# Depthwise convolution taps folded into the X projection of a Mamba block

**Profile.** One profiled execution on the slowest core, in us unless ns is written; L12 is line 12 of the kernel. 1 busy time (PEld: TensorE's weight loads), 2 busy tenths in 40 slices (PEclk: granted clock), 3 DMA queues, 4 the chain that ended last, 5 costly groups with the idle time before them and its releaser, 6 DMA issues. The chain is left out here.

```text
span 6849.6 us, 51417 instructions
## 1 busy us (share of the span) xinstructions
PE 4912.0 (72%) x12674; PEld 1601.4 (23%) x12674; DVE 5459.5 (80%) x6068; ACT 4148.1 (61%) x7116; POOL 3388.8 (49%) x2532
## 2 busy tenths in 40 slices
PE   3567777777777776777777777767777777777678
PEld 0122222222222222222222222222222222222223
DVE  5887887788788787878878877788788788878883
ACT  4566556666666665666666665656666666656554
POOL 3554545554555544545445454455554454554451
PEclk7678788888888887888878888888888888888889
DMA  5766666666766666766666666666666666666671
GB/s 164 195 176 178 176 177 186 179 173 174 192 184 184 180 172 165 196 174 178 177 171 184 178 180 173 173 178 188 181 180 172 175 184 184 183 174 172 170 196 35
DMA packets 365843, 1200.31 MB, mean 175 GB/s; under 512 B 69040, under 2 KB 70096, under 8 KB 365288
## 3 DMA queue, kind: packets, MB, share of 16 engines
q1 hardware_dynamic: 365544, 1197.03, 64.3%
HBM read 1112.87 MB, written 83.89 MB: 175 GB/s over the span
## 5 line engine op out<-in xcount | busy, mean ns | idle before, releaser
L987 POOL TENSOR_TENSOR dd<-dd,bs 128x512 f32<-128x512 f32 x2048 | 2738.6, 1347 | 2310.7 <-DMA dd<-spill 2306.9
L825 DVE TENSOR_TENSOR_SCAN pa<-pa,state,dd 128x512 f32<-128x512 f32 x2048 | 2587.0, 1278 | 526.4 <-ACT pa L598 469.0
L598 ACT ACTIVATE pa<-dd,small_s 128x512 f32<-128x512 f32 x2048 | 1381.4, 685 | 379.3 <-DMA dd<-spill 349.1
L794 DVE TENSOR_TENSOR hy<-pa,cs 128x1024 f32<-128x1024 f32 x1024 | 1246.1, 1217 | 19.4 <-DVE pa L825 0.5
L389 PE MATMUL ga<-tn_s,w_s 128*128 128x512 f32 x2048 | 1081.4, 668 | 30.1 <-ACT gl L584 20.5
L409 PE MATMUL gd<-hc,w_s 128*128 128x512 f32 x2048 | 1033.4, 638 | 44.3 <-DVE hc L831 44.3
L593 ACT ACTIVATE state<-pa 128x2 f32<-128x2 f32 x1024 | 172.2, 168 | 1012.1 <-DVE hy L794 1011.1
L381 PE MATMUL py<-hy,red_s 128*32 128x512 f32 x4096 | 672.1, 735 | 156.1 <-DVE hy L794 156.1
L409 PEld LDWEIGHTS gd<-hc,w_s 128*128 128x128 f32 x2048 | 396.7, 202 | 654.7 <-issue 585.1
L389 PEld LDWEIGHTS ga<-tn_s,w_s 128*128 128x128 f32 x2048 | 394.6, 206 | 618.5 <-issue 464.4
L1008 POOL TENSOR_TENSOR v<-v,xcs 128x512 f32<-128x512 f32 x128 | 162.2, 1267 | 742.4 <-DVE v L855 742.4
(11 more groups left out here) (135 smaller groups left out, 6147.3 us busy)
## 6 DMA issues: line engine op xcount, KB each, us to landing
dd<-spill SPq DMA_DIRECT2D x2048, 384.0 KB, 5.5
dd<-spill SPq DMA_DIRECT2D x2048, 128.0 KB, 7.2
spill<-v SPq DMA_DIRECT2D x128, 512.0 KB
xn_s<-in_x SPq DMA_DIRECT2D x32, 512.0 KB, 12.1
x_s<-in_x SPq DMA_DIRECT2D x32, 512.0 KB, 10.7
out_y<-fin_s SPq DMA_DIRECT2D x64, 256.0 KB, 5.2
w_s<-in_w SPq DMA_DIRECT2D x2, 2048.0 KB
wf_s<-in_wf SPq DMA_DIRECT2D x1, 256.0 KB
```

The lines of the kernel that those rows point to most:

```text
L598: f(pa[:, u % 4, :], dd[:, u % SLOTS, 0, :], ACT.Exp, scale=col("A", group(u)[2])).then_inc(sem["exp"], 1)
L794: tt(hy[:, at:at + 2, :], pa[:, 2 * j % 4:2 * j % 4 + 2, :], cs[:, c % 2, :].unsqueeze(1).to_broadcast([P, 2, T]), ALU.mult).then_inc(sem[ ...
L825: nc.vector.tensor_tensor_scan(pa[:, u % 4, :], pa[:, u % 4, :], dd[:, u % SLOTS, 1, :], state_at(i % PER_IMAGE, n), ALU.mult, ALU.add).th ...
L987: tt(at, at, bs[:, c % 2, :], ALU.mult).then_inc(sem["bx"], 1)
```

**Starting point.**

| what | value |
|---|---|
| median of 3 runs | 6858.73 us (6857.62 to 6860.14) |
| the profiled execution, its own time | 6851.48 us |
| span of the profiled execution | 6849.6 us |
| mean granted TensorE clock | 0.826 of full speed |
| TensorE matmul busy | 4912.0 us (72%) |
| VectorE busy | 5459.5 us (80%) |
| ScalarE busy | 4148.1 us (61%) |
| GpSimd busy | 3388.8 us (49%) |
| DMA engines, busy share of their time | 64.3% |

**Computes.**

```python
x_norm = layernorm(x_flat, g_norm, b_norm)
# four chunks of 64 channels, each a sequence of 4096 positions
xz = xs @ W_in.T
xc, z = (xz[..., :DI], xz[..., DI:])
xt = jnp.transpose(xc, (0, 2, 1))
xt = lax.conv_general_dilated(xt, W_conv, (1,), [(KC - 1, 0)], feature_group_count=DI)
xc = jax.nn.silu(jnp.transpose(xt + b_conv[None, :, None], (0, 2, 1)))
x_dbl = xc @ W_xproj.T          # then dt, B, C and the scan over 16 states
```

**Change tried.** The input of the projection, `xs`, gets three columns ahead of its 512, which hold the last three positions of the tile before, or zeros at the start of an image. At the start of the kernel VectorE multiplies the X weights with each of the four taps. TensorE then accumulates four matmuls over four shifted windows of `xs`, and ScalarE takes the finished convolution out of PSUM with one operation where there were four. The state column, which the scans start from, also has one slot where there was one for each tile of an image.

```diff
-            to_act(c, "X", [(wx_s[:, cx % 2, :], xs[:, cx // 2, :])])
-            to_act(c, "Z", [(wz_s[:, cx % 2, :], xs[:, cx // 2, :])])
+            to_act(c, "X", [(wx_s[:, k, cx % 2, :], xs[:, cx // 2, k:k + T]) for k in range(KC)])
+            to_act(c, "Z", [(wz_s[:, cx % 2, :], xs_now[:, cx // 2, :])])
...
-            act.wait_ge(*after("conv", i, (c, KC - 2)))
             act.wait_ge(*after("ga_evac", i, (c, "Z")))
             f(ge[:], za[:], ACT.Exp, scale=-1.0).then_inc(sem["neg_exp"], 1)
...
             act.wait_ge(*after("dt", i, c))
-            act.wait_ge(*after("halo", i, (c - 1) % CH, back=1 if c == 0 else 0))
-            f(xh[:, KC - 1:], x_in, ACT.Copy)
-            f(acc, x_in, ACT.Identity, scale=col("conv", KC - 1), bias=col("b_conv"))
-            f(halo_at(j % PER_IMAGE, cx, 1), ga2[ga_bank((c, "X"))][:, T - KC + 1:T], ACT.Copy).then_inc(sem["ga_evac"], 1)
-            f(xh[:, 0:KC - 1], halo_at(j % PER_IMAGE, cx, 0), ACT.Copy).then_inc(sem["halo"], 1)
-            act.wait_ge(*after("dt", i, c))
+            f(acc, x_in, ACT.Identity, bias=col("b_conv")).then_inc(sem["ga_evac"], 1)
             f(zc, full(c, "Z"), ACT.Copy).then_inc(sem["ga_evac"], 1)
...
+        if c == 1 and u == 12 and on(-1, i):
+            act.wait_ge(*after("ga_evac", i, (1, "Z")))
+            edge = zeros[:] if (i + 1) % PER_IMAGE == 0 else xs[:, :, T:]
+            f(xs[:, :, 0:KC - 1], edge, ACT.Copy).then_inc(sem["edge"], 1)
...
+            for k in range(KC):
+                link(tt(wx_s[:, k], wx_once, taps_s[:, k, :].unsqueeze(1).to_broadcast([P, 2, P]), ALU.mult))
...
-            for k in range(KC - 1):
-                if CONV_SLOTS[k] == u:
-                    if k == 0:
-                        dve.wait_ge(*after("halo", i, c))
-                    else:
-                        dve.wait_ge(*after("conv", i, (c, k - 1)))
-                    stt(acc, xh[:, k:k + T], col("conv", k), acc, ALU.mult, ALU.add).then_inc(sem["conv"], 1)
```

More of the change, by code:

```diff
@@ L33 @@
 LATE_SLOTS = [2, 3, 4, 5, 9, 10, 11, 12, 13, 14]
-CONV_SLOTS = [10, 10, 10]
 WEIGH_SLOTS = [3, 4, 5, 6]
@@ L49 @@
 EXP_CAP = 2.0 ** 60
-SMALL = dict(conv=KC, b_conv=1, b_dt=1, D=1, g=KT, b=KT, g1=1, b1=1, b_fc1=2, b_fc2=1, skip=1,
+SMALL = dict(b_conv=1, b_dt=1, D=1, g=KT, b=KT, g1=1, b1=1, b_fc1=2, b_fc2=1, skip=1,
              bn_g=KT, bn_b=KT, bn_mean=KT, bn_var=KT, moe_b1=NE * 2, A_log=UNITS,
              A=UNITS, g_head=KT, bn_s=KT, bn_t=KT, bn_ns=KT, bn_nt=KT, bn_v=KT, one=1, eps=1, head_add=1)
-LOADED = sum(list(SMALL.values())[:17])
+LOADED = sum(list(SMALL.values())[:16])
 COL, _at = {}, 0
@@ L117 @@
     reduced=_four, ga_full=_ga, gd_full=_gd,
-    ga_evac=_ga, exp=_exp, saved=_saved, halo=_prep_in, neg_exp=_prep_in, ln_g=_prep_in, gate=_prep_in,
+    ga_evac=_ga, exp=_exp, saved=_saved, neg_exp=_prep_in, ln_g=_prep_in, gate=_prep_in,
     ln_o=[(0, 1)], gate_o=[(0, 1)], rstd=_pairs, rstd_h=[(0, -1)], rstd_t=[(0, 1)], sp_exp=_prep, sp_ln=_prep,
     yn_aff=_pairs, skip_in=[(0, 0), (1, 0)], tail_sq=[(0, 1)], head_sq=[(0, -1)],
-    xs=[(0, -1)], topk_exp=[(0, 1)], late_gelu=[(e, 1) for e in range(4, 8)],
-    gd_evac=_gd, weighted=[(e, 2) for e in range(4, 8)], scan=_unit, hc_mul=_two, conv=[((c, k), lag) for c, lag in _prep_in for k in range(KC - 1)],
+    edge=[(0, -1)], xs=[(0, -1)], topk_exp=[(0, 1)], late_gelu=[(e, 1) for e in range(4, 8)],
+    gd_evac=_gd, weighted=[(e, 2) for e in range(4, 8)], scan=_unit, hc_mul=_two,
     yd=_shifted, cap=_prep_in, cap_o=[(0, 1)], sp_err=_prep, sp_round=_prep, xc=_prep, sp_sum=_prep, dt=_prep,
@@ L187, in ga_before, with build @@
     return 0
-def build(nc, x, small, wx, wz, wdtl, wdtr, wb, wc, wo, wf1, wf2, wout, w1, w2, b2, router,
+def build(nc, x, small, wx, taps, wz, wdtl, wdtr, wb, wc, wo, wf1, wf2, wout, w1, w2, b2, router,
           mean256, mean64, red, iota, sele, ident, spill, out):
@@ L208, in build @@
         small_s = sb("small_s", [P, NSMALL])
-        wx_s, wz_s = sb("wx_s", [P, 2, P]), sb("wz_s", [P, 2, P])
+        wx_s, wz_s = sb("wx_s", [P, KC, 2, P]), sb("wz_s", [P, 2, P])
         wdtl_s, wdtr_s, wdt_s = sb("wdtl_s", [RK, P]), sb("wdtr_s", [RK, P]), sb("wdt_s", [P, P])
@@ L223, in col @@
             return small_s[:, COL[name] + k:COL[name] + k + n]
-        state = sb("state", [P, (PER_IMAGE + 1) * CH * UNITS])
-        halo = sb("halo", [P, (PER_IMAGE + 1) * CH * (KC - 1)])
-        xn, xs = sb("xn_s", [P, KT, T]), sb("xs_s", [P, KT, T])
+        state = sb("state", [P, N_UNITS + 1])
+        zeros = sb("zeros", [P, KT, KC - 1])
+        xn, xs = sb("xn_s", [P, KT, T]), sb("xs_s", [P, KT, KC - 1 + T])
+        xs_now = xs[:, :, KC - 1:]
         sq2, rs2 = sb("sq2", [P, KT, T]), sb("rs2", [P, T])
-        xh = sb("xh", [P, T + KC - 1])
         za, ge = sb("za", [P, 2, T]), sb("ge", [P, 2, T])
@@ L241, in build @@
         hy = sb("hy", [P, RING, T])
+        taps_s = hy[:, 0, :].rearrange("p (k d) -> p k d", k=KC)
+        wx_once = hy[:, 1, 0:2 * P].rearrange("p (h d) -> p h d", h=2)
         yg = sb("yg_s", [P, 2, T])
@@ L257, in build @@
         py, ga2, gd = bank("py"), [bank(f"ga{k}") for k in range(2)], bank("gd")
-        loads = [(small_s[:, 0:LOADED], small), (wx_s, wx), (wz_s, wz), (wdtl_s, wdtl), (wdtr_s, wdtr),
+        loads = [(small_s[:, 0:LOADED], small), (wx_once, wx), (taps_s, taps), (wz_s, wz), (wdtl_s, wdtl), (wdtr_s, wdtr),
                  (wb_s, wb), (wc_s, wc), (wo_s, wo), (wf1_s, wf1), (wf2_s, wf2), (wout_s, wout), (w1_s, w1),
@@ L551, in _ @@
             act.wait_ge(derived, 1)
-            def halo_at(slot, cn, ahead):
-                start = (slot + ahead) * (CH * (KC - 1)) + cn * (KC - 1)
-                return halo[:, start:start + KC - 1] if isinstance(slot, int) else halo[:, bass.ds(start, KC - 1)]
             def one(i):
@@ L589, in save @@
                 def save(c, j, lag):
-                    start = ((i - lag) % PER_IMAGE + 1) * N_UNITS + c * UNITS + 2 * j
-                    to = state[:, start:start + 2] if isinstance(i, int) else state[:, bass.ds(start, 2)]
+                    start = c * UNITS + 2 * j
+                    to = state[:, start:start + 2]
                     f(to, pa[:, 2 * j % 4:2 * j % 4 + 2, T - 1], ACT.Copy).then_inc(sem["saved"], 1)
@@ L650, in one @@
                             act.wait_ge(*after("xs", i, 0, back=1))
-                            f(skip[:, k, :], xs[:, k, :], ACT.Identity, scale=col("skip"), bias=col("b_fc2")).then_inc(sem["skip_in"], 1)
+                            f(skip[:, k, :], xs_now[:, k, :], ACT.Identity, scale=col("skip"), bias=col("b_fc2")).then_inc(sem["skip_in"], 1)
                         if c == 3 and on(1, i) and u - 1 in LATE_SLOTS:
@@ L702, in one @@
                             affine(c)
+                        if c == 1 and u == 12 and on(-1, i):
+                            act.wait_ge(*after("ga_evac", i, (1, "Z")))
+                            edge = zeros[:] if (i + 1) % PER_IMAGE == 0 else xs[:, :, T:]
+                            f(xs[:, :, 0:KC - 1], edge, ACT.Copy).then_inc(sem["edge"], 1)
                         if c == 1 and u == 13 and on(-1, i):
+                            act.wait_ge(*after("edge", i, 0))
                             act.wait_ge(*after("xn", i, 0))
@@ L706, in one @@
                             for k in range(KT):
-                                ins = f(xs[:, k, :], xn[:, k, :], ACT.Identity, scale=col("g_head", k), bias=col("b", k))
+                                ins = f(xs_now[:, k, :], xn[:, k, :], ACT.Identity, scale=col("g_head", k), bias=col("b", k))
                             ins.then_inc(sem["xs"], 1)
@@ L745, in _ @@
             nc.vector.memset(state[:], 0.0)
-            nc.vector.memset(halo[:], 0.0)
+            nc.vector.memset(zeros[:], 0.0)
             nc.vector.memset(col("one"), 1.0)
@@ L777, in _, with state_at @@
             dve.sem_inc(derived, 1)
-            def state_at(slot, n):
-                start = slot * (CH * UNITS) + n
-                return state[:, start:start + 1] if isinstance(slot, int) else state[:, bass.ds(start, 1)]
+            def state_at(n):
+                at = N_UNITS if n is None else n
+                return state[:, at:at + 1]
             def one(i):
@@ L825, in one @@
                             nc.vector.tensor_tensor_scan(pa[:, u % 4, :], pa[:, u % 4, :], dd[:, u % SLOTS, 1, :],
-                                                         state_at(i % PER_IMAGE, n), ALU.mult, ALU.add).then_inc(sem["scan"], 1)
+                                                         state_at(n if i % PER_IMAGE else None), ALU.mult, ALU.add).then_inc(sem["scan"], 1)
                         if c == 0 and on(2, i) and u in WEIGHT_SLOTS:
@@ L1042 @@
     small = np.concatenate([
-        L0["W_conv"].reshape(DI, KC), L0["b_conv"][:, None], L0["b_dt"][:, None], L0["D_par"][:, None],
+        L0["b_conv"][:, None], L0["b_dt"][:, None], L0["D_par"][:, None],
```

(2 more changed lines are left out.)

**Estimate beforehand.** The prediction took spill reloads to bound chunks 0, 2 and 3, and the output gate chunk 1. A 32 us gain less 7 us gave 6858.7 - 25, or 6834 us, range 6755 to 6885 us.

**Outcome.** New time over old: 0.993, so faster.

The kernel after takes 6812.12 us (median of 4 runs, 6804.02 to 6823.96) against 6859.43 us for the kernel before in the same set: a ratio of 0.993, 95% interval 0.9912 to 0.9947, about 47 us less. The profiled execution took 6804.02 us with a span of 6802.2 us.

The account below looks back on a forecast made before the run.

Parts of the forecast that it names:

- the cause to which it gave its 32 us: Chunk 1: removed ScalarE copies bring the output gate about a microsecond sooner, gaining 1.0 us of 2.26, over 32 tiles.
- the taps were not what ended last: Chunks 0, 2 and 3: reloads behind the GpSimd spill end last, so removing the 289.3 us of taps counts nothing there.
- the price of the added matmuls: TensorE, every chunk: three more matmuls at 1.06 us each, the expert matmuls' price, 3.2 us a chunk.
- the rival: Chunks 0 and 3: four X matmuls at 1.43 us delay ScalarE's exponentials; 1 us lost per chunk, 6890 us; slower chance 0.22.
- what makes chunk 1 shorter: Chunk 1: the output gate VectorE waits for ends last, sooner only by the removed ScalarE copies, about a microsecond.
- The sum: Whole kernel: 32 us from chunk 1 less 7 us for first load, weight products and late X evacuations; 6834 us.

**Why the prediction was right, and why for the wrong reason.**

The forecast was 6834 us, in a range from 6755 to 6885; 6812 us were measured. The direction was right and the size half of what came, 25 us for 47, and one step of the explanation was wrong. That the forecast came this near is in part luck: the cause to which it gave its 32 us brought some 14 us on its own (6854.6 against 6868.2 us with taps and copies gone and no matmul added), and the cause that brought the gain stood in it only as a cost.

**Right: the taps were not what ended last.** The prediction gave the 289 us of VectorE work (the three tap operations of each chunk) no value in three chunks of four, because the operands that end those chunks are loaded back from DRAM (the reload) behind the spill of a GpSimd product that lies before the taps. With the taps' work put back on VectorE, and nothing waiting for it, the kernel stayed at 0.994 of the time before. With the reload made independent of the spill in both kernels the same change was worth 277 us, from 6846.1 to 6568.7 us, of which the taps' own share was not taken apart. Freeing the reload in the kernel before alone saved only 0.25%, with an interval from 0 to 0.5%; the taps then ran beside GpSimd's products and took 1193 ns each instead of 753.

**Right: the price of the added matmuls.** Three more in each chunk were put at 3.2 us and measured 3.1 us (402 us by 128).

**Right: the rival did not come in.** It held that late X evacuations in chunks 0 and 3 (ScalarE taking X out of PSUM) would hold up the exponentials past the landing of the loads. In chunk 0 ScalarE began to take X 3.2 us later, counted from the chunk's third scan (24.50 for 21.33), but the exponential of unit 14, which waits for its load, moved by only 0.1 us (30.15 for 30.06); chunk 0 grew by 0.2 us, within its scatter. In chunk 3 it began 0.8 us later, and the chunk did not grow. The 1.43 us that the rival took as a common time of one X matmul are only a mean: in the kernel before 82 of the 128 took 1.0 to 1.2 us, and 43 took 1.7 to 2.1.

**Wrong: what makes chunk 1 shorter.** The prediction said that the output gate, for which VectorE waits in chunk 1, "comes sooner only by the ScalarE copies that go, about a microsecond". But ScalarE, with its copies still to do, already waited for TensorE's Z matmul in the kernel before (0.31 us, in all 32 rounds), so their going alone could not bring the gate forward. With the copies put back the gain stayed (ratio 0.9926 against 0.993). With taps and copies gone but one X matmul instead of four, the kernel fell back to 0.9979. And with three useless X matmuls, whose result is thrown away, in two chunks of four of the otherwise unchanged kernel before, the time was 6821.9 us, a ratio of 0.9937, the gain of the change. **The main cause of the measured outcome is therefore TensorE's granted clock, which the added matmuls keep up for the Z matmul behind them**: in chunk 1 Z starts when it did but takes 1.44 us on average instead of 2.07. No run changed the clock without adding matmuls; that it is the clock, and not the matmuls in some other way, is read from Z's start and length. The prediction counted the three matmuls only as a cost, with 1.43 us each as its rival's price, and never asked what their work would do to the matmuls behind them.

The chain in chunk 1 is this. Before, TensorE waited 5 us between X and Z, and Z then ran at the lower of its two clock levels (1.2 GHz) in 2.08 us; ScalarE takes Z in program order ahead of the output gate, so gate and VectorE came late. With three more matmuls in that wait, Z starts at the full level (2.4 GHz) in 22 of 27 rounds (none before), and ScalarE is done with Z 0.6 us sooner, the mean of the timelines. The copies have a share in these 0.6 us, but only behind the quicker Z: with the added matmuls and the copies both in place it was 0.3 us. Another 0.7 us comes from VectorE's addition into `x1` behind the gate: it fell from 1944 to 1206 ns, since it now mostly begins before a GpSimd product does, where in 25 of 32 rounds before the product had begun first. Together these are about the 1.27 us of chunk 1, 41 us over 32 rounds.

The mean clock does not say where the gain lies. It rose from 0.773 to 0.812 in chunk 0 and from 0.835 to 0.867 in chunk 2, and neither chunk got shorter. In chunk 3 it rose from 0.893 to 0.925, and the chunk got 0.49 us shorter, 16 us over 32 rounds; that is 1.6 standard errors, and which of its matmuls made it was not taken apart. Taps and copies gone without the added matmuls saved 0.2%, with an interval of 0.03 to 0.38%.

The Trainium skill, "TensorE: Matmul & The Clock Gate", Part 1, says that the default state is throttled, and activity releases the throttle. The traces agree: the granted clock took only the levels 0.5 and 1.0, and Z of chunk 1 started at the higher one in 22 of 27 rounds, instead of none, when the wait ahead of it was partly filled.

The Trainium skill, "SBUF — State Buffer", Who interferes with whom, says that a VectorE instruction with two SBUF inputs contends with a GpSimd instruction that reads SBUF. The rows agree for both places: 753 to 1193 ns for the taps, and 1207 to 2149 ns for the addition. They also show that an overlap alone did not slow the addition: it took 2149 ns where a product had begun first, and 1207 where VectorE had.

**The sum.** The prediction had 32 us for chunk 1 and took off 7 us for the first load, the weight products and late X evacuations. By the means of the middle rounds chunk 1 brought 41 us and chunk 3 another 16 us that the prediction did not have, chunk 0 took back about 8 us, within its scatter, and the start cost 1.6 us (the first softplus product ended at 65.11 us instead of 63.48). That this comes out at 47 us is partly chance: the two rounds at either end gained more than the mean, and from the third scan of the last chunk to the end the kernel after took 6.6 us more; that was not taken apart. For the lower bound of 6755 us the prediction gave no working.

**What to carry to other kernels.**

Before counting added matmuls as a cost, look at what the granted clock is in the matmuls behind them, and whether a short one that others wait for runs at the lower level after a wait: work put into that wait may be worth more than what it was meant to replace. When a change removes work from one engine and adds it to another, test both halves alone; here the half that looked like the gain (taps and copies gone, one X matmul) was worth at most 0.4% alone, and the half that looked like the price (three more matmuls) made it. Two causes that hide each other, as the reload of the operands and the taps did, each look worthless when taken away alone.

**What was not expected of the hardware.**

Useless TensorE work made the kernel quicker: 6821.9 us with three discarded matmuls in each of 64 chunks, against 6864.4 us. And one and the same VectorE addition took 1207 or 2149 ns by which began first, it or a GpSimd product, though they overlapped either way; GpSimd's recorded spans are rough, but in the 25 slow rounds the product was 0.14 to 0.29 us ahead. The three tap operations grew from 753 to 1193 ns each when GpSimd's operands came sooner, so that freeing these loads alone slowed VectorE and saved only 0.25%.
